# A third buffer for the fifth gate, the last norm's sums in PSUM, and minus one in the mix's bias

## What was changed

`aT`'s two pieces and a third one (`spare` is allotted just ahead of other small pieces, and the third buffer runs on over those) take the fifth gate in turn. The sums and the squares of the last norm lie in PSUM banks 0 and 1, and VectorE adds all squares. The reciprocal is copied to PSUM bank 7 for VectorE's scaling, which leaves the output five banks in place of six. The mix's bias is lowered by one once, so that the stored x1 is x1 less one, and the passes that took one away at the end are gone.

```diff
@@ -76,6 +76,7 @@
 SLOT0 = {P2: 0, Z12: UNITS_SET, Z13: UNITS_SET + HALF // 2, P3: 2 * UNITS_SET + HALF // 2}
 ALL_SLOTS = SLOT0[P3] + SLOTS[P3]
 G5_COLS = 8
+G5_BUFFERS = 3
 Z12_TILE = 3 * C
 TRI_GROUP = 4
 NTRI = C // TRI_GROUP
@@ -93,7 +94,7 @@
 STORE_STEPS = 2
 SCALE_FIRST = 11
 SCALE_LEAD = 7
-OUT_BANKS = 6
+OUT_BANKS = 5
 
 
 W_SETS = (Z12, P2, P3, Z13)
@@ -182,10 +183,12 @@
         x_mv = arena.take(WB * 2)
         gq = arena.take(8 * WB)
         tuples = [arena.take(RUNS * 3) for _ in range(2)]
+        spare = arena.take(192)
         std = [arena.take(RUNS) for _ in range(2)]
         rstd_p, shift_p = ([arena.take(RUNS) for _ in range(RING + 1)] for _ in range(2))
         factors_3 = arena.take(4 * HALF)
         shift_3, rstd_3 = factors_3[:, 0:2 * HALF], factors_3[:, 2 * HALF:4 * HALF]
+        g5_out = [*aT, view(spare, 0, [[1, G5_COLS * C]])]
         x_tuples = view(factors_3, 0, [[1, NXCHUNK * 4 * 6]])
         gmat, fcw = view(rstd_x, 0, [[1, 5 * P]]), view(rstd_x, 5 * P, [[1, P]])
 
@@ -222,10 +225,9 @@
 
 
         GPX = TRI_GROUP * HALF
-        tri_buffers = view(rstd_x, 0, [[1, 6 * GPX]])
-        z_sums = tri_buffers[:, 0:3 * GPX]
-        sum_z, squares_a, squares_b, *z_square = (tri_buffers[:, n * GPX:(n + 1) * GPX] for n in range(6))
-        z_first, z_total = factors_3[:, 0:HALF], factors_3[:, HALF:4 * HALF]
+        tri_buffers = view(rstd_x, 0, [[1, 3 * GPX]])
+        z_square = [tri_buffers[:, n * GPX:(n + 1) * GPX] for n in range(3)]
+        z_first, z_total = factors_3[:, 0:HALF], factors_3[:, HALF:3 * HALF]
         std_z, rstd_z = (W[:, n * HALF:(n + 1) * HALF] for n in range(2))
 
         POOL_STEPS = [3, 5, 7, 9, 11, 13]
@@ -236,7 +238,7 @@
         x_l = [sem(f"x_loaded{s}") for s in range(NXCHUNK)]
         s3_l = [sem(f"z3_stats_loaded{s}") for s in range(2)]
         st_S, st_A, st_Z, st_B = (sem(f"x1_stored_from_{w}") for w in "SAZB")
-        g5_st = [sem(f"gate5_stored{s}") for s in range(2)]
+        g5_st = [sem(f"gate5_stored{s}") for s in range(G5_BUFFERS)]
         up_xl, up_gl = ([sem(f"update_{w}_loaded{q}") for q in range(4)] for w in ("x1", "gate"))
         o_st = sem("out_stored")
 
@@ -259,16 +261,16 @@
 
         u_var, u_root, u_norm = sem("z_var_ready"), sem("z_rooted"), sem("z_norm_ready")
         first_r, z_less, z_sq = sem("first_mean_ready"), sem("first_mean_subtracted"), sem("z_squared")
-        sq_dve, sq_pool, sums_0 = sem("squares_added_by_dve"), sem("squares_added_by_pool"), sem("sums_zero")
-        sum_r, u_x_dve = sem("sums_added"), sem("x1_less_one_by_dve")
+        sq_r, sums_0, sum_r = sem("squares_added"), sem("sums_zero"), sem("sums_added")
         u_sc, u_sc_pool, u_t, u_ev = (sem(f"z_{w}") for w in ("scaled", "scaled_by_pool", "turned", "copied"))
-        u_p, u_v, u_e, u_r, u_x, u_low, u_o = (sem(f"update_{w}") for w in ("product", "gated", "exp", "relu", "x1_less_one",
-                                                                          "lower", "out"))
+        u_p, u_v, u_e, u_r, u_low, u_o = (sem(f"update_{w}") for w in ("product", "gated", "exp", "relu", "lower", "out"))
         chain_s = sem("dve_chain")
 
         W_OF = {s: W[:, W_AT[s][0]:W_AT[s][0] + W_AT[s][1]] for s in W_AT}
         bank = [ps[:, n * BANK:(n + 1) * BANK] for n in range(8)]
         small_bank = 6
+        z_sums, sum_z, squares = ps[:, 0:2 * BANK], bank[0], bank[1]
+        rstd_dve = bank[7][:, 0:HALF]
         out_bank = [bank[2 + k % OUT_BANKS] for k in range(STEPS)]
         NCONST = 16 * 8
 
@@ -364,15 +366,11 @@
 
             return view(bank[2 + g % 6], 0, [[1, HALF], [P, TRI_GROUP]])
 
-        POOL_GROUPS = [g for g in range(NTRI) if g % 4 == 3]
         LATE_GROUPS = 3
 
-        def square_added(eng, g):
-
-            by_pool = g in POOL_GROUPS
-            eng.wait_ge(sq_pool if by_pool else sq_dve, len([n for n in range(g + 1) if (n in POOL_GROUPS) == by_pool]))
-
-        G5_STORES = HALF // G5_COLS
+        def g5_stores(buffer):
+
+            return len(range(buffer, HALF // G5_COLS, G5_BUFFERS))
 
         with nc.Block() as block:
             @block.sync
@@ -435,8 +433,8 @@
                 for n in range(2 * CHUNKS_SET, 4 * CHUNKS_SET):
                     load(n)
 
-                for k in range(2):
-                    sp.wait_ge(g5_st[k], 16 * G5_STORES // 2)
+                for k in range(G5_BUFFERS):
+                    sp.wait_ge(g5_st[k], 16 * g5_stores(k))
                 for q in range(4):
                     if q == 0:
                         sp.wait_ge(turned, 4 * UNITS_SET)
@@ -498,14 +496,8 @@
                 for g in range(LATE_GROUPS):
                     pool.wait_ge(z_2, g + 1)
                     less_first(g)
-                pool.wait_ge(sums_0, 1)
-                for g in range(NTRI):
-                    if g + LATE_GROUPS < NTRI:
-                        less_first(g + LATE_GROUPS)
-                    if g in POOL_GROUPS:
-                        pool.wait_ge(z_sq, g + 1)
-                        wait(pool, sq_pool, POOL_GROUPS.index(g))
-                        pool.tensor_tensor(squares_b, squares_b, z_square[g % 3], ALU.add).then_inc(sq_pool, 1)
+                for g in range(LATE_GROUPS, NTRI):
+                    less_first(g)
 
                 def z_scale(k):
                     z = view(Z, k * BANK, [[C, STEP_J], [1, C]])
@@ -715,7 +707,7 @@
                         if unit % UNITS_SET >= 2 or s == P3:
                             act.wait_ge(proj, slots_of(unit - 2) + 1)
                         elif s == Z13:
-                            act.wait_ge(g5_st[unit % 2], 16 * G5_STORES // 2)
+                            act.wait_ge(g5_st[unit % 2], 16 * g5_stores(unit % 2))
                     act.activation(dst, src, ACT.Copy).then_inc(evac, 1)
 
                 def sigmoid(g):
@@ -730,15 +722,16 @@
                     at, n = slot_banks(g)[0], g - SLOT0[Z12]
                     k, c0 = n // (G5_COLS // 2), n % (G5_COLS // 2) * 2 * C
                     act.wait_ge(proj, g + 1)
-                    wait(act, g5_st[k % 2], 16 * (k // 2))
-                    act.activation(view(aT[k % 2], c0, [[C, 2], [1, C]]),
+                    wait(act, g5_st[k % G5_BUFFERS], 16 * (k // G5_BUFFERS))
+                    act.activation(view(g5_out[k % G5_BUFFERS], c0, [[C, 2], [1, C]]),
                                    view(ps, at + P, [[Z12_TILE, 2], [1, C]]), ACT.Sigmoid).then_inc(g5_r, 1)
                     wait(act, gated, g - 1)
                     act.activation(view(sg[g % 2], 0, [[C * 2, 2], [2, C], [1, 2]]),
                                    view(ps, at + C, [[BANK, 2], [1, C], [Z12_TILE, 2]]), ACT.Sigmoid).then_inc(sig, 1)
                     if c0 == (G5_COLS - 2) * C:
                         act.wait_ge(g5_r, n + 1)
-                        act.dma_start(sg5_d[:, k * G5_COLS * C:(k + 1) * G5_COLS * C], aT[k % 2]).then_inc(g5_st[k % 2], 16)
+                        act.dma_start(sg5_d[:, k * G5_COLS * C:(k + 1) * G5_COLS * C], g5_out[k % G5_BUFFERS]
+                                      ).then_inc(g5_st[k % G5_BUFFERS], 16)
 
                 def root(k):
 
@@ -833,17 +826,10 @@
                     if u + 2 < 4 * UNITS_SET:
                         copy_turned(u + 2)
 
-                def less_one(q):
-                    act.wait_ge(up_xl[q], 16 * M)
-                    act.activation(up_x[q], up_x[q], ACT.Copy, bias=-1.0).then_inc(u_x, 1)
-
-
                 for g in range(NTRI):
-                    if g in (NTRI // 2, 3 * NTRI // 4):
-                        less_one(g // (NTRI // 4) - 2)
                     act.wait_ge(*((z_less, g + 1) if g < LATE_GROUPS else (z_2, g + 1)))
                     if g >= 3:
-                        square_added(act, g - 3)
+                        act.wait_ge(sq_r, g - 2)
                     act.activation(view(z_square[g % 3], 0, [[TRI_GROUP, HALF], [1, TRI_GROUP]]), group_ap(g),
                                    ACT.Square).then_inc(z_sq, 1)
                 act.wait_ge(u_var, 1)
@@ -960,6 +946,8 @@
                 dve.memset(eps, EPS).then_inc(eps_r, 1)
                 p_stats(0)
                 dve.wait_ge(const_l, NCONST)
+                fcb = cols[:, 2 * NNORM:2 * NNORM + 1]
+                link(dve.tensor_scalar(fcb, fcb, -1.0, None, ALU.add))
                 for k in range(NNORM):
                     scale_k, shift_k = cols[:, k:k + 1], cols[:, NNORM + k:NNORM + k + 1]
                     if k == W_NORM["l5"]:
@@ -1025,7 +1013,6 @@
                     ins.then_inc(mixw_r, 1)
                 dve.wait_ge(gn_mm, 3)
                 bias_x = gq[:, 3 * WB:4 * WB]
-                fcb = cols[:, 2 * NNORM:2 * NNORM + 1]
                 dve.tensor_scalar(bias_x, bank[small_bank][:, 2 * WB:3 * WB], -1.0, fcb, ALU.mult, ALU.add).then_inc(bias_r, 1)
 
 
@@ -1104,7 +1091,7 @@
 
                 def z_scale(k):
                     z = view(Z, k * BANK, [[C, STEP_J], [1, C]])
```

(28 more changed lines are left out.)

## What the kernel has to compute

```python
x = x + window_mix(group_norm(x))      # 4x4 windows, 16x16 matrix fc_w, bias fc_b
r = ln1(group_norm(x)); b_, c = ln2(z2), ln3(z3)
z12 = lin(r, l1) * sigmoid(lin(r, g1)) # and z13 (l2, g2), p2 from b_, p3 from c
t1 = einsum('bikc,bkjc->bijc', p2, z12)
t2 = einsum('bikc,bjkc->bjic', p3, z13)
z = sigmoid(lin(r, g5)) * lin(ln5(t1 + t2), l5)   # ln5 over the 64 channels; g5 is the fifth gate
out = x + elu(z)                       # elu(v) = relu(v) + min(exp(v), 1) - 1
```

## Where the time went without the edit

| | |
|---|---|
| median of 3 runs | 527.8 us (523.66 to 555.34) |
| the profiled execution | 528.94 us; span of its slowest core, core 0, 527.1 us |
| spans of the other cores | 507.7 to 519.2 us |
| mean granted TensorE clock | 0.903 (core 0), 0.922 to 0.938 (others) |
| busy, core 0 | PE 423.5 us (80%), DVE 388.6 (74%), ACT 278.4 (53%), POOL 281.2 (53%) |
| chain of waits, by engine | PE 44%, DVE 14%, POOL 13%, DMA 12%, ACT 8%, issue 6% |
| largest DMA share of that chain | the store of the fifth gate (`sg_d<-arena`), 6% of the span |
| the stages on core 0 | z12 about 210 to 297 us, second triangle 437 to 477, update loop 486 to 524 |

### Profiler output for the unedited kernel

How to read it: one execution, slowest core, us unless ns; L and a number is a source line. 1 busy time by engine, 2 the same in 40 slices (tenths; PEclk the granted TensorE clock), 3 DMA queues, 4 the chain that set the end, 5 groups by cost and what they waited for, 6 DMA issues and landing times.

```text
span 527.1 us, 9699 instructions; the slowest of 8 cores (507.7 to 527.1 us)
## 1 busy us (share of the span) xinstructions
PE 423.5 (80%) x3472; PEld 330.7 (63%) x3472; DVE 388.6 (74%) x978; ACT 278.4 (53%) x576; POOL 281.2 (53%) x242
## 2 busy tenths in 40 slices
PE   0884748959897896968879899999999998931973
PEld 0473635323346774857658799888888888930973
DVE  3998874977998685747564540589899856998895
ACT  1077361746666554736545533666666662344675
POOL 0896960003263369869935000377877704873497
PEclk9999685999997798979797899999999999975898
DMA  8989970799997262598583100444444309049034
GB/s 256 331 269 306 339 269 1 205 242 333 225 339 232 81 260 81 131 278 290 181 300 120 62 1 1 157 153 159 149 156 153 121 6 236 1 134 265 0 121 199
DMA packets 48598, 94.12 MB, mean 179 GB/s; under 512 B 18724, under 2 KB 35494, under 8 KB 40872
## 3 DMA queue, kind: packets, MB, share of 16 engines
q1 hardware_dynamic: 27304, 72.54, 43.2%
q10 hardware_dynamic: 21248, 20.97, 13.5%
HBM read 68.34 MB, written 25.17 MB: 177 GB/s over the span
## 4 chain that ended last, share of the span: by engine, by line
PE 44%; DVE 14%; POOL 13%; DMA 12%; ACT 8%; issue 6%; ACTq 2%; SPq 1%; POOLq 0%; DVEq 0%
PE ps L564 14%; PE ps L548 10%; PE ps L579 7%; PE ps L589 7%; DMA sg_d<-arena 6%; DVE arena L888 4%; PE ps L634 4%; POOL arena L472 4%; POOL arena L469 4%; DMA arena<-x 4%; POOL arena L527 3%; DVE arena L1119 2%; ACT arena L789 2%; ACTq L797 2%; ACT arena L786 2%
## 5 line engine op out<-in xcount | busy, mean ns | idle before, releaser
L469 POOL TENSOR_TENSOR arena<-arena 128x512 f32<-128x512 f32 x126 | 144.7, 1166 | 196.0 <-DVE arena L906 101.1
L564 PE MATMUL ps<-arena 64*128 64x128 f32 x1536 | 117.2, 295 | 1.7 <-ACT arena L719 1.1
L564 PEld LDWEIGHTS ps<-arena 64*128 64x128 f32 x1536 | 98.8, 197 | 18.5 <-issue 16.1
L548 PE MATMUL ps<-arena 128*128 128x128 f32 x512 | 90.1, 304 | 23.2 <-ACT arena L719 16.1
L727 ACT ACTIVATE arena<-ps 128x512 f32<-128x512 f32 x96 | 57.4, 598 | 68.5 <-PE ps L564 58.4
L951 DVE TENSOR_TENSOR arena<-ps,arena 128x512 f32<-128x512 f32 x80 | 54.9, 686 | 46.9 <-ACT arena L727 46.4
L548 PEld LDWEIGHTS ps<-arena 128*128 128x128 f32 x512 | 59.4, 151 | 44.8 <-issue 26.1
L719 ACT ACTIVATE arena<-ps 128x512 f32<-128x512 f32 x128 | 76.1, 597 | 9.7 <-PE ps L548 9.6
L579 PE MATMUL ps<-arena 64*128 64x192 f32 (+1 forms) x512 | 59.9, 362 | 13.0 <-ACT arena L719 11.8
L634 PE MATMUL ps<-arena 128*128 128x512 f32 x128 | 62.6, 635 | 9.1 <-ACT arena L789 9.0
L936 DVE TENSOR_TENSOR arena<-arena 128x512 f32<-128x512 f32 x74 | 66.3, 906 | 0.1
(11 more groups left out here) (115 smaller groups left out, 434.9 us busy)
## 6 DMA issues: line engine op xcount, KB each, us to landing
arena<-z SPq DMA_DIRECT2D x24, 1024.0 KB, 6.5
arena<-x SPq DMA_DIRECT2D x16, 1024.0 KB, 20.3
x_cols<-arena ACTq DMA_DIRECT2D x16, 512.0 KB, 5.8
x_rows<-arena ACTq DMA_DIRECT2D x16, 512.0 KB, 7.8
arena<-x_cols SPq DMA_DIRECT2D x8, 1024.0 KB, 8.8
arena<-x_rows SPq DMA_DIRECT2D x8, 1024.0 KB, 4.8
sg_d<-arena ACTq DMA_DIRECT2D x16, 256.0 KB, 4.0
arena<-x_cols SPq DMA_DIRECT2D x16, 256.0 KB, 6.1
```

What stands on the lines that cost most here:

```text
L469: pool.tensor_tensor(x, x, factor_ap(unit, shift_p, shift_3, shift_x), ALU.add).then_inc(shifted, 1)
L548: ins = pe.transpose(bank[unit % 2][:, t * P:(t + 1) * P], x[:, t * TILE:(t + 1) * TILE], ident)
L564: ins = pe.matmul(o, x, w, start=True, stop=True)
```

## Measured

Run time went down by 5.0%.

The changed kernel takes 502.69 us (median of four runs, 500.51 to 503.18) beside 528.57 us (median of four) for the kernel before: a ratio of 0.950, with a 95% interval of 0.945 to 0.956. Run again later, it gave 0.950 (0.939 to 0.962). The change makes the kernel 26 us faster; 20 us were forecast. Some executions of either kernel are longer as a whole (555.34 us for one of the four before; 535.79 us for a later one of the changed kernel, with granted clocks of 0.80 to 0.82 on half of its cores), and the ratios leave them out, the medians do not.

What follows compares the result with a forecast made beforehand. Each stage has its own limit: TensorE, held up by ScalarE's store waits, in z12, and VectorE in the second triangle; savings of 8 + 4 + 4 + 4 = 20 us take 527.8 to 508 us, range 499 to 519.

Steps and rivals of the forecast that it cites:

- The 8 us for the buffer: z12 stage: a third fifth-gate buffer removes nearly all of ScalarE's 18.7 us of store waits, shortening it by about 8 us.
- the 4 + 4 us for the second triangle: Second triangle: sums and squares at 0.68 us save about 4 us; shorter chain after the last group saves 4 us.
- the strongest rival: Whole span: TensorE without pauses is granted 0.85, not 0.903, adding 26 busy us, for 534 us; chance of slower 0.03.
- GpSimd's last addition: After the second triangle's last group: its 2.74 us leaves the chain, within a 4 us saving there.
- The update loop: Scaling falls from 1.12 to 0.68 us, ten times, and two minus-one passes go: VectorE loses 8 us, 4 us count.

## Afterwards

### Why the prediction was right, and which steps missed

The forecast was 508 us (499 to 519), 20 us off; it took 502.7 us, 26 us off. The direction and the range held, and so did the main mechanisms: ScalarE's waits for the stores went, and VectorE's operations fell to 0.68 us. The steps under the sizes missed more than the sum shows. The 8 us for the buffer and the 4 + 4 us for the second triangle came out nearly right by luck, from errors that cancelled, and the strongest rival had the wrong sign.

The main cause of the gain is that two kinds of standing still were taken away. ScalarE's waits for the stores of the fifth gate, with TensorE stopped behind them, are the larger: with two buffers again the kernel took 512.3 us, and the z12 stage, which projects the x1 columns and stores the fifth gate, 85.9 us in place of 74.2. The other is VectorE held up by GpSimd where both work on SBUF: with the sums of the last norm back in SBUF it took 509.1 us, and with only the reciprocal back in SBUF 507.2 us.

- The buffer: about 8 us were forecast, from 11.1 us that TensorE lost behind ScalarE's copies, less some that it would make up or lose again to the loads. The mean over the cores went from 82.4 to 74.2 us, so 8.2 us, but not by this sum. The 11.1 us were those of core 0; as a mean over the cores TensorE waited 7.1 us for these copies before and 0.6 us after. Its idle time fell by 4.5 us only, since other waits, for the loads among them, took back 2 us, as was forecast in kind. The step that failed is the clock behind a pause, which was put at nothing: on core 0, behind a store that took 9.88 us to land, the granted clock was 0.50, and 13 matmuls took 2.96 us, where 14 take 1.49 at full clock. An estimate from stretches of 2 us over the stage (idle us of TensorE, and its busy us times what the granted clock lacks to 1) gives 4.5 us less idle time and 3.6 us less lost to the clock, 8.1 us together. For going back to two buffers alone it gives 5.9 and 6.2 us, 12.1 together, where the stage grew by 11.7 us.
- The strongest rival was that TensorE, with its pauses gone, would be granted a lower clock (0.85, 534 us). The opposite happened. From 212 to 274 us, most of the z12 stage, the granted clock was 0.92 as a mean over the cores before and 0.97 after, and the lowest core of the whole run rose from 0.903 to 0.921. TensorE was fuller and faster at once.
- The second triangle: 33 us for three operations at 0.68 us per group, 4 us saved, and 4 more at its end from GpSimd's last addition of 2.74 us. The sum of 8 is about what came (7.8 us to the reduction, and 0.7 from the reduction to the reciprocal), but its parts were wrong, so this sum held by luck: 7.4 us between the first and the last addition, and 0.35 us behind them. The operations take 0.68 us each but follow each other every 0.60 us, so 48 of them are 29 us and not 33. And GpSimd's last addition, though it stood on the chain, ran beside VectorE's last ones, and all that it added was a gap of 1.25 us, into which one more square of VectorE now fits. The end of that stretch on core 3 of the kernel before (start us, us, operation; L508 is GpSimd's addition of a square, L1119 and L1127 are VectorE's additions of a sum and of a square, L1154 is the reduction):

```profile
459.39 2.73 POOL L508 TENSOR_TENSOR arena<-arena 128x512 f32<-128x512 f32 x1 [4.96 <-ACT arena L847]
459.72 0.68 DVE L1119 TENSOR_TENSOR arena<-arena 128x512 f32<-128x512 f32 x1
460.32 0.68 DVE L1127 TENSOR_TENSOR arena<-arena 128x512 f32<-128x512 f32 x1
462.25 1.75 DVE L1154 TENSOR_REDUCE arena<-arena 128x384 f32<-128x1536 f32 x1 [1.25 <-POOL arena L508]
```

- That operations on SBUF would fall to 0.68 us, the figure of the addition from PSUM, was right, and for a reason the prediction didn't name: with the sums in SBUF and GpSimd idle they took 0.68 us as well. What costs is the overlap with GpSimd, and moving the squares off GpSimd with the sums left in SBUF left the stretch from the first addition to the reduction at 41.2 us against 41.1 before.
- The update loop: 4 us forecast, 5.0 measured. VectorE's scaling from SBUF again cost the loop 3.6 us, the passes of minus one 0.8 us. The prediction took the two together as 8 us of VectorE's work, half of which would count. Of the passes, which took 3.3 us before, little counted: put back, they took 2.4 us, the loop grew by 0.8 us, and on core 6 VectorE's waits for TensorE in the loop fell from 5.5 to 4.2 us. The scaling counted for more than its own time suggests, since it also slowed GpSimd, which ends the loop: its output sum took 1.28 us after the change and 1.46 us before. That row on core 0 of the kernel before:

```profile
L527 POOL TENSOR_TENSOR arena<-arena 128x512 f32<-128x512 f32 x16 | 23.1, 1463 | 8.5 <-DVE arena L1180 8.0
```

- Five output banks in place of six were not tried alone: no run shows what they cost.

The stages account for 21.5 us of the mean core. The rest up to 26 us probably lies in what the two profiled executions don't share: other executions of the kernel before had a mean core of about 517 us, not 515.5, and the slowest core stands 3 to 12 us above the mean in either kernel.

### What to carry to other kernels

A wait that stops TensorE can cost more than its length: look at the granted clock of the microseconds behind it. Put a buffer where a store's landing time (here up to 9.9 us beside the loads, 2.0 us at the least) exceeds what the other buffers take to fill (here 4.2 us each). Read a wait on all cores: the slowest one need not be typical (core 0 lost 11.1 us here, the mean core 7.1). Where VectorE and GpSimd work at the same time and one VectorE operand can live in PSUM, put it there, even for accumulators that no matmul touches; moving the squares from GpSimd to VectorE while all stayed in SBUF brought nothing to that stretch here. Before counting an operation on the chain as a gain, look at what runs beside it, since only the gap that it leaves goes.

### What the runs showed of the hardware

- With fewer pauses TensorE was granted the full clock for longer: 14.5 us per core at the low level in 210 to 274 us with two buffers, 4.75 us with three, the only difference in the kernel being the buffer. Other traces with three buffers had 5.25 to 8.5 us, and that of the kernel before, with two, 10.0 us.
- A VectorE operation of two tensors of 128x512 in f32 takes 0.68 to 0.69 us from SBUF alone with GpSimd idle, from PSUM and SBUF to SBUF, and to PSUM. With GpSimd at work throughout, the all-SBUF form took 1.00 us for a sum and 1.60 to 1.76 us for a square, and GpSimd's own subtraction 1.44 us in place of 1.13. It also goes the other way: GpSimd's last addition took 2.73 us beside VectorE's all-SBUF ones, which kept their 0.68 us.
